# The last expert loop of a four-layer kernel, with the order of its steps changed on three engines

## The edit

The last stage no longer calls the shared helpers but has its own loops, on TensorE, ScalarE and VectorE. The earlier layer's loop still calls the helpers, and the instructions of the last stage are the same ones; only their order changes. TensorE: the old order of a round i is transposes of pair i + 2, gate and up of i + 1, down product of i; the new one is gate and up of i + 1, down product of i, transposes of i + 2. ScalarE: the old order is copy of i + 2, tanh of i + 1; the new one is tanh of i + 1, copy of i + 2. VectorE: the old order is hidden rows of i + 1, weighted rows of i; the new one is weighted rows of i, hidden rows of i + 1.

```diff
@@ -2835,9 +2835,45 @@
                 if 2 * i % GROUP3 == 0:
                     pe.wait_ge(s_expert[2 * i // GROUP3], 16 * (F3_W0 + 1))
 
+            def turn_rows(i):
+                for e in (2 * i, 2 * i + 1):
+                    pe.wait_ge(s_xg[e % XSLOTS], 16 * (GATHERED3 + e // XSLOTS + 1))
+                pe.wait_ge(s_gT_out, TURNED3 + i - 1)
+                for k in range(2):
+                    for c in range(C):
+                        ins = pe.transpose(gT_ps[i % 2][:, k, c, :], xg[:, (2 * i + k) % XSLOTS, c * P:(c + 1) * P], ident[:, :])
+                ins.then_inc(s_gT, 1)
+
+            def gate_up(i):
+                weights_ready(pe, i)
+                pe.wait_ge(s_gT_out, TURNED3 + i + 1)
+                pe.wait_ge(s_hid3, FIRST3 + i - 1)
+                for k in range(2):
+                    for a in range(2):
+                        for c in range(C):
+                            at = (2 * c + a) * P
+                            ins = pe.matmul(gu3_ps[i % 2][:, k, a, :], f3_w[:, 2 * i + k, at:at + P], xgT[:, i % 2, k, c, :],
+                                            start=(c == 0), stop=(c == C - 1))
+                ins.then_inc(s_gu3, 1)
+
+            def down(i):
+                pe.wait_ge(s_hid3, FIRST3 + i + 1)
+                pe.wait_ge(s_y3, 2 * (FIRST3 + i - 1))
+                for k in range(2):
+                    ins = pe.matmul(dn3_ps[i % 2][:, k, :], hid3[:, i % 2, k, :], f3_w[:, 2 * i + k, 2 * D:3 * D],
+                                    start=True, stop=True)
+                ins.then_inc(s_dn3, 1)
+
             pe.wait_ge(s_f3_dve, ROWS)
-            pairs_tensor(pe, FIRST3, TURNED3, GATHERED3, 0, PAIRS3, xg, xgT, hid3, None,
-                         lambda i, k: f3_w[:, 2 * i + k, :], weights_ready)
+            turn_rows(0)
+            turn_rows(1)
+            gate_up(0)
+            for i in range(PAIRS3):
+                if i + 1 < PAIRS3:
+                    gate_up(i + 1)
+                down(i)
+                if i + 2 < PAIRS3:
+                    turn_rows(i + 2)
 
         def l3_ffn_scalar(act, turns):
             act.wait_ge(s_f3_load, 16 * 4)
@@ -2849,7 +2885,25 @@
             act.activation(is_high.rearrange("p t e h -> p (t e h)"), is_high.rearrange("p t e h -> p (t e h)"),
                            ACT.Copy, scale=at_plus_1).then_inc(s_f3_act, 1)
 
-            pairs_scalar(act, FIRST3, TURNED3, 0, PAIRS3, xgT, act3)
+            def turn_out(i):
+                act.wait_ge(s_gT, TURNED3 + i + 1)
+                act.wait_ge(s_gu3, FIRST3 + i - 1)
+                act.activation(xgT[:, i % 2, :, :, :].rearrange("p e c s -> p (e c s)"),
+                               gT_ps[i % 2].rearrange("p e c s -> p (e c s)"), ACT.Copy).then_inc(s_gT_out, 1)
+
+            def tanh(i):
+                act.wait_ge(s_gu3, FIRST3 + i + 1)
+                act.wait_ge(s_hid3, FIRST3 + i - 1)
+                act.activation(act3[:, i % 2, :, :], gu3_ps[i % 2][:, :, 0, :], ACT.Tanh, scale=0.5).then_inc(s_tanh3, 1)
+
+            turn_out(0)
+            turn_out(1)
+            tanh(0)
+            for i in range(PAIRS3):
+                if i + 1 < PAIRS3:
+                    tanh(i + 1)
+                if i + 2 < PAIRS3:
+                    turn_out(i + 2)
 
         def l3_ffn_vector(dve, st):
             spread = lambda v, n: v.to_broadcast([P, NT, n])
@@ -2921,7 +2975,21 @@
                     dve.tensor_scalar(y3[:, e % YSLOTS, :], dn3_ps[i % 2][:, k, :], xg[:, e % XSLOTS, D + e:D + e + 1], None,
                                       ALU.mult).then_inc(s_y3, 1)
 
-            pairs_vector(dve, FIRST3, PAIRS3, act3, hid3, rows_out)
+            def hidden(i):
+                dve.wait_ge(s_tanh3, FIRST3 + i + 1)
+                dve.scalar_tensor_tensor(out=act3[:, i % 2, :, :], in0=act3[:, i % 2, :, :], scalar=1.0,
+                                         in1=gu3_ps[i % 2][:, :, 0, :], op0=ALU.add, op1=ALU.mult).then_inc(s_own3, 1)
+                dve.wait_ge(s_own3, FIRST3 + i + 1)
+                dve.wait_ge(s_dn3, FIRST3 + i - 1)
+                dve.scalar_tensor_tensor(out=hid3[:, i % 2, :, :], in0=act3[:, i % 2, :, :], scalar=0.5,
+                                         in1=gu3_ps[i % 2][:, :, 1, :], op0=ALU.mult, op1=ALU.mult).then_inc(s_hid3, 1)
+
+            hidden(0)
+            for i in range(PAIRS3):
+                dve.wait_ge(s_dn3, FIRST3 + i + 1)
+                rows_out(i)
+                if i + 1 < PAIRS3:
+                    hidden(i + 1)
 
             for h in range(OUT_PARTS):
                 part = slice(h * NT // OUT_PARTS, (h + 1) * NT // OUT_PARTS)
```

## The program it belongs to

```python
def _moe_forward(x, w_cls, bias, w_gate_up, w_down):
    ...
    buf = jnp.zeros((E, CAP, H), xf.dtype).at[ids_s, pos].set(x_exp[order], mode='drop')
    gu = jnp.einsum('ech,ehf->ecf', buf, w_gate_up)
    g, u = jnp.split(gu, 2, axis=-1)
    act = jax.nn.silu(g) * u
    y = jnp.einsum('eci,eih->ech', act, w_down)
    valid = (ids_s < E) & (pos < CAP)
    y_tok = jnp.where(valid[:, None], y[jnp.clip(ids_s, 0, E - 1), jnp.clip(pos, 0, CAP - 1)], 0.0)
    y_exp = jnp.zeros((N, H), xf.dtype).at[order].set(y_tok).reshape(T, K, H)
    routed_out = jnp.einsum('tk,tkh->th', w_r, y_exp)
    out = routed_out * (1.0 + w_z.sum(-1, keepdims=True))
    return out.reshape(x.shape)
...
x = x + jnp.tanh(g_ffn[3]) * _L3_ffn_ref(_layernorm(x, axis=-1), L3_ffn_w_cls, L3_ffn_bias, L3_ffn_w_gate_up, L3_ffn_w_down)
```

## Where the time went without the edit

| | |
|---|---|
| median of 3 runs | 1050.04 us (1041.43 to 1054.94) |
| the profiled execution | 1042.37 us |
| its span in the profile | 1039.4 us |
| TensorE busy | 782.6 us (75%) |
| VectorE busy | 621.3 us (60%) |
| ScalarE busy | 412.7 us (40%) |
| GpSimd busy | 313.4 us (30%) |
| first gather of the loop | 904.74 us |
| last store of the loop issued | 1020.83 us |

### One profiled run, no edit

One profiled execution on the slowest core, in us unless ns is written; L12 is line 12 of the kernel. 1 busy time (PEld: TensorE's weight loads), 2 busy tenths in 40 slices (PEclk: granted clock), 3 DMA queues, 4 the chain that ended last, 5 costly groups with the idle time before them and its releaser, 6 DMA issues.

```text
span 1039.4 us, 15352 instructions
## 1 busy us (share of the span) xinstructions
PE 782.6 (75%) x5375; PEld 545.4 (52%) x5378; DVE 621.3 (60%) x1690; ACT 412.7 (40%) x983; POOL 313.4 (30%) x375
## 2 busy tenths in 40 slices
PE   7898799987999558777798999998964543265560
PEld 4675455566888457654455555554532322164550
DVE  3553766665887464345578797887847775722231
ACT  2441243331211112111868888888935432011110
POOL 2401000002332035526127053441132321167762
PEclk9998999999999779988889999999966655578885
DMA  8500000000000367963000000000048002035445
GB/s 317 158 1 1 0 1 1 1 1 1 1 2 10 136 208 257 270 201 100 8 1 12 2 2 12 2 2 2 2 182 360 0 1 81 20 74 84 78 69 147
DMA packets 30856, 72.86 MB, mean 70 GB/s; under 512 B 6806, under 2 KB 17751, under 8 KB 29404
## 3 DMA queue, kind: packets, MB, share of 16 engines
q1 hardware_dynamic: 22332, 56.67, 15.5%
q0 software_dynamic: 8448, 15.21, 7.6%
HBM read 57.69 MB, written 14.17 MB: 69 GB/s over the span
## 4 chain that ended last, share of the span: by engine, by line
PE 50%; DVE 20%; issue 9%; ACT 8%; DMA 6%; POOL 5%; SPq 1%; DVEq 0%; POOLq 0%; ACTq 0%
PE psum L1883 5%; PE psum L712 4%; PE psum L1384 3%; PE psum L1835 3%; PE psum L1901 3%; PE psum L1861 3%; PE psum L743 2%; PE psum L1121 2%; DMA ffn_region<-in_f_experts_dram 2%; ACT attn_region L1992 2%; DVE attn_region L2069 2%; PE psum L1061 2%; DMA l_sums<-ffn_region,scratch 1%; PE psum L362 1%; POOL scratch L2788 1%
## 5 line engine op out<-in xcount | busy, mean ns | idle before, releaser
L1992 ACT ACTIVATE attn_region<-attn_region 128x256 f32<-128x256 f32 x256 | 126.6, 500 | 5.8 <-DVE attn_region L2074 5.2
L2069 DVE CUSTOM_DVE_ANT_0 attn_region<-psum,attn_region 128x256 f32<-128x256 f32 x256 | 93.1, 420 | 36.1 <-PE psum L1861 32.2
L1883 PE MATMUL psum<-ident,attn_region 128*128 128x128 f32 x640 | 106.9, 291 | 10.0 <-ACT scratch L2005 8.7
L1883 PEld LDWEIGHTS psum<-ident,attn_region 128*128 128x128 f32 x640 | 69.2, 144 | 62.6 <-issue 46.4
L1434 DVE SCALAR_TENSOR_TENSOR scratch<-scratch,psum 128x256 f32<-128x256 f32 x36 | 15.2, 421 | 129.4 <-ACT scratch L1421 129.4
L201 POOL TENSOR_TENSOR ln_rstd<-ln_mv,minus_half 128x2 f32<-128x2 f32 x20 | 14.1, 706 | 234.6 <-DVE ln_mv L185 215.7
L2005 ACT ACTIVATE scratch<-psum 128x512 f32<-128x512 f32 x120 | 69.6, 588 | 21.2 <-PE psum L1883 21.1
L712 PE MATMUL psum<-ffn_region,xT 128*128 128x512 f32 x128 | 61.0, 614 | 0.0
L1783 POOL TENSOR_TENSOR scratch<-attn_region 128x512 f32<-128x512 f32 x16 | 20.4, 1274 | 131.3 <-ACT attn_region L1995 130.1
L2796 POOL DMA_INDIRECT l_sums<-ffn_region,scratch x32 | 50.6, 1580 | 26.1 <-DVE ffn_region L2921 18.8
L1901 PE MATMUL psum<-scratch,attn_region 128*32 128x128 f32 x1024 | 55.2, 288 | 0.9 <-ACT scratch L2011 0.9
(11 more groups left out here) (391 smaller groups left out, 1856.3 us busy)
## 6 DMA issues: line engine op xcount, KB each, us to landing
ffn_region<-in_f_experts_dram SPq DMA_DIRECT2D x33, 384.0 KB, 5.3
attn_region<-in_f_experts_dram SPq DMA_DIRECT2D x4, 3072.0 KB, 20.3
l_expert_rows<-prob SPq DMA_DIRECT2D x16, 256.0 KB, 4.7
ffn_region<-in_f_w_dram SPq DMA_DIRECT2D x1, 2048.0 KB, 11.9
attn_region<-in_l_wo_dram SPq DMA_DIRECT2D x1, 2048.0 KB, 20.5
attn_region<-in_l_w_dram SPq DMA_DIRECT2D x1, 1536.0 KB, 6.5
ffn_region<-in_f_gate_dram SPq DMA_DIRECT2D x1, 1408.0 KB, 6.0
attn_region<-in_l_w_dram SPq DMA_DIRECT2D x4, 256.0 KB, 5.5
```

Source lines behind the costliest of these rows:

```text
L1883: ins = pe.transpose(l2_pt_ps[n % 2][:, t * P:(t + 1) * P], probs[:, t, g * P:(g + 1) * P], ident[:, :])
L1992: ins = act.activation(ps, ps, ACT.Exp, bias=l2_neg[:, u % 2, r, g:g + 1], accum_out=l2_sum[:, j, h:h + 1])
L2069: st.mark(dve.tensor_tensor_reduce(out=l2_prob[:, u % 2, g, r * S:(r + 1) * S], in0=l2_sc[g][:, r * S:(r + 1) * S], in1=l2_mask[:, b % 2, ...
```

## Forecast, written ahead of the run

GpSimd was taken to set the loop's pace, 3.18 us an expert. Losing six waits (8.8 us) and an earlier first store (0.8 us) made 9.6 us less, 1040.4 us; predicted 1040 us, range 1030 to 1049.

## On the chip

Run time went down by 0.72%.

| | before | after |
|---|---|---|
| median of 20 runs | 1049.38 us (1037.02 to 1055.01) | 1040.12 us (1030.38 to 1045.45) |
| ratio, 95% interval | | 0.9928 (0.9902 to 0.9955) |
| the profiled execution | 1042.37 us | 1045.09 us |
| its span | 1039.4 us | 1043.3 us |
| span start to first gather of the loop | 904.74 us | 917.67 us |

A forecast was written before the change was run, and what follows sets the result against it.

The forecast's parts named there:

- The main cause: On TensorE, transposes released by a late gather, then gate and up, stood ahead of the down product that GpSimd's stores wanted.
- the 2.83 us: TensorE's gate and up in the old order, 2.83 us between the transposes and the down product.
- The six waits in the middle: GpSimd's stores at every fourth expert waited for VectorE's weighted rows; all six waits should go, 8.8 us.
- The first store, 0.8 us earlier: The loop's first store no longer stands behind one set of transposes and the next pair's hidden rows, an estimated 0.8 us.
- The tail: The last eight stores hang on each other's landing and keep their length, 15.9 us from first issue to last.
- What was added: On TensorE, one pair's transposes, ScalarE's copy, gate and up and down product in one line: 5.7 us expected, at most 6.5.
- The way to a slower kernel: TensorE's line, with store landings awaited ahead of hidden rows, takes 7.6 us a pair; about 1060 us; slower by over 2%: 0.02.
- The sum: Whole kernel: 9.6 us less, or 1040.4 us; within 2%: 0.94.
- the theories: Follow-up readings of the store waits: gathers late at the transposes, against VectorE's order, the old order itself, or any gather wait.

## Looking back

### Why the prediction was right, and where one term was not

**The main cause.** GpSimd issues one row store and one row gather for each expert, and these 3.19 us set the pace of the loop. In the old order TensorE ran, for each pair, the transposes of two pairs ahead, then gate and up of the next pair, and only then the down product whose rows the next store needed. The transposes waited for a gather that GpSimd had issued only three experts before that store. From the gather's issue to the store's it took 8.63 us (966.77 to 975.40 in the trace), while GpSimd alone would have been there after 7.67 (0.99 for the gather itself, 0.30 ahead of the next store, and two rounds of 3.19). So it stood still for the difference, 0.96 us above the 0.30 us of any issue, and for 0.96 to 2.29 us at every fourth store.

Why at every fourth store, and not at every second, can be read from two rounds that follow each other in the trace before. The rows from 973.15 on, but for the one at 974.65, are those of the second, which ends without a wait:

```profile
966.77 0.99 POOL L2788 DMA_INDIRECT scratch<-l_rows,scratch  x1 [0.30 <-DVE ffn_region L2921]
969.69 1.09 PE L1363 MATMUL psum<-ident,scratch 128*128 128x128 f32 x4 [4.15 <-issue]
970.57 2.83 PE L1384 MATMUL psum<-scratch,attn_region 128*128 128x128 f32 x16
973.15 0.99 POOL L2788 DMA_INDIRECT scratch<-l_rows,scratch  x1 [0.30 <-issue]
974.65 0.87 DVE L2921 TENSOR_SCALAR ffn_region<-psum,scratch 128x256 f32<-128x256 f32 x2
976.14 0.63 PE L1363 MATMUL psum<-ident,scratch 128*128 128x128 f32 x4 [1.88 <-issue]
976.61 1.95 PE L1384 MATMUL psum<-scratch,attn_region 128*128 128x128 f32 x16
979.81 0.87 DVE L2921 TENSOR_SCALAR ffn_region<-psum,scratch 128x256 f32<-128x256 f32 x2
```

In the first TensorE had stood idle for 4.15 us and ran at a granted clock of 0.62 from the transposes to the down product; gather to rows took 7.88 us. In the second it had stood idle for 1.88 us only and ran at 1.00; gather to rows took 6.66 us, and with the 0.75 us from rows to store that fits into 7.67. It is so in all of the middle: the six rounds ahead of a wait had an idle time of 4.0 to 6.2 us, a clock of 0.50 to 0.62 and a way of 7.88 to 9.20 us, and the five between them 0.2 to 1.9 us, 1.00 and 6.58 to 6.69 us. So the old order fell behind only where the wait for the gather went together with a lowered clock (0.50 throughout, or a half clock that rose to the full one on the way). The prediction took the 2.83 us as the price of gate and up, without the clock in it. With VectorE's new order alone the six rounds ahead of a wait ran at 0.50 to 0.56 too. No run here changed the clock alone.

The new order takes the late gather out of that way. From the first store to store 24 the loop took 85.40 us before and 76.60 after, 24 times GpSimd's pace. With TensorE's and ScalarE's new order alone that stretch also took 76.60 us, with VectorE's alone 83.89. With the old order kept, but every gather issued 6.4 us earlier through two more buffers, the six waits for rows were gone as well, and up to store 22 the loop took 70.27 us where the new order took 70.21: that names lateness of the gather, not the order, as what had to be removed. And with the down product left behind the transposes, but gate and up (2.83 us) taken out of the way from gather to rows, the stretch took 76.58 us.

**The six waits in the middle, 8.8 us.** That these waits would all go was forecast as 8.8 us and measured as 8.80. This was read off the old timeline: GpSimd's pace from its own rows, the waits above it from the idle times, and the new room of one pair, 6.4 us, against waits of at most 2.6 us. In the trace after, the rows of experts 14 and 15 are begun 5.4 us before their store goes out.

**The first store, 0.8 us earlier.** The prediction had the first store no longer stand behind one set of transposes and one pair's hidden rows. This is the term that did not come out. The first store came 15.21 us after the first gather instead of 14.83, so 0.38 us later, not 0.8 earlier. What was left out is TensorE's clock. It enters the loop at 1.2 GHz (granted 0.50), after a stretch of light work (busy for 41.9 of the 104 us up to 904 in the trace before, granted 0.56), and rises to 2.4 GHz within the first products. In the trace before it rose 9.6 us after the first gather, and in the trace after 12.1 us, so that the 32 gate and up products of the first two pairs took 5.86 us after against 2.86 + 1.95 before. One-microsecond windows of the trace after show the rise (start:end, length, busy us of TensorE, its weight loads, VectorE, ScalarE and GpSimd, then the granted clock, the DMA share and GB/s):

```profile
927.00:928.00 1.00, 1.00 (x7) 1.00 (x6) 0.00 (x0) 0.00 (x0) 0.53 (x1) 0.50 0.49 129
928.00:929.00 1.00, 1.00 (x7) 1.00 (x7) 0.00 (x0) 0.00 (x1) 0.00 (x0) 0.50 0.55 148
929.00:930.00 1.00, 1.00 (x7) 1.00 (x7) 0.55 (x2) 0.38 (x1) 0.00 (x0) 0.60 0.00 0
930.00:931.00 1.00, 1.00 (x11) 1.00 (x11) 0.29 (x1) 0.00 (x0) 0.00 (x0) 1.00 0.00 0
```

And of the trace before:

```profile
913.00:914.00 1.00, 1.00 (x7) 1.00 (x7) 0.00 (x0) 0.32 (x1) 0.69 (x2) 0.50 0.28 101
914.00:915.00 1.00, 1.00 (x9) 1.00 (x9) 0.00 (x0) 0.00 (x0) 0.61 (x1) 0.81 0.56 148
915.00:916.00 1.00, 1.00 (x11) 1.00 (x11) 0.21 (x1) 0.57 (x2) 0.00 (x0) 1.00 0.56 155
```

The moment of the rise is not the change's doing. The run with only VectorE's new order, which has the old order on TensorE, also rose 12.1 us after its first gather, and its first store came at 15.64 us; the run with only TensorE's and ScalarE's new order rose after 10.4 us, and its first store came at 14.72. At one and the same rise, 12.1 us, the new order on TensorE and ScalarE thus gave 15.64 - 15.21 = 0.43 us. VectorE's part can be read between the first down product and its weighted rows: 1.42 us with the old order there (917.39 to 918.81 in the trace before) and 1.07 with the new one (931.04 to 932.11 in the trace after), 0.35 us less. Together that is 0.78 us, so the change gave what was forecast for it, and the clock took more than that back. An estimate from the same traces: gate and up of one pair take 3.78 us at a granted 0.50 and 2.05 at 1.00, so a rise 2.5 us later costs some 1.1 us, and 1.1 less 0.78 is near the 0.38 measured. The Trainium skill, page "TensorE: Matmul & The Clock Gate", section "What's actually happening", says that the number of slow matmuls at the start differs from run to run of one kernel. No kernel here has two traces to show that; over the six kernels, with the same instructions ahead of the loop, the rise came 9.6 to 12.1 us after the first gather.

**The tail keeps its length.** Forecast as unchanged at 15.9 us; it went from 15.86 to 15.64. There each store waits for the landing of the store of two before it. The chain of waits after shows it:

```profile
1011.37 4.14 DMA l_sums<-ffn_region,scratch
1015.55 0.69 issue
1016.24 3.61 DMA l_sums<-ffn_region,scratch
1019.88 0.49 DVE ffn_region L2975
1020.58 3.80 DMA l_sums<-ffn_region,scratch
1024.43 0.47 issue
1025.12 3.78 DMA l_sums<-ffn_region,scratch
```

Each link is a landing of 3.6 to 4.1 us, and no compute engine but VectorE for 0.49 us is in it.

**What was added.** Transposes, copy, gate and up and down product now stand in one line, estimated at 5.7 us a pair and at most 6.5. What the line takes went by the clock. The first such round, at the full clock and with its gathers issued long before, took 4.04 us (931.04 to 935.08), inside GpSimd's 6.4. The way to a slower kernel, a line of 7.6 us a pair, did not come about. At a half clock the line alone took 7.06 us (953.78 to 960.84, granted 0.52), over the bound of 6.5 and over GpSimd's 6.38 for a pair, since its gate and up took 3.78 us and not 2.83. With the wait for a gather ahead of it that round took 8.56 us from one down product to the next (950.56 to 959.12), the longest in the middle. Its rows were still 3.94 us ahead of their store, and the rounds at the full clock made the time good.

**The sum.** Forecast 9.6 us less, 1040.4. The loop of the profiled execution gave 8.64: 8.80 in the middle, 0.22 in the tail, and 0.38 lost before the first store. The medians gave 9.3 and the ratio 7.5 (4.7 to 10.3), so the sum lies inside the interval, and the time of 1040.12 us is the predicted one. It was added up from 1050.04 us, the median of three runs, which lay 0.7 us above the median of twenty. That the two medians differ by more than the loops is within what the runs of one kernel spread, 18 us before and 15 after; part of the closeness is luck.

### What to carry to other kernels

Where an engine works at its own pace and only now and then waits, take its bare pace from its rows and add up what the waits hold above it: that is all that a new order can give, and here the six waits held 8.84 us by the rows and their loss gave 8.80. Then compare two numbers, not two orders: how long it is from the issue of a load to the use that the pacing engine waits for, and how long that engine takes from the one to the other by itself. Take the first at the clock that the engine's own wait leaves it: here the way from gather to rows was 6.6 us at the full clock and 7.9 to 9.2 where part or all of it ran at the half. If the first is longer, it makes no difference whether the load is issued earlier or work is moved from behind it, as two buffers more brought store 22 to within 0.06 us of where the new order has it, counted from the first store.

### What the hardware showed

- In the middle of the loop an indirect store with addition costs GpSimd 1.59 us and an indirect gather 0.99, each with 0.30 us ahead of it, and from the first gather to the issue of the last store, 63 of the 64, they hold it for 80.59 us before and after, while the DMA share in the middle went from 0.48 to 0.53. The Trainium skill, page "DMA: Bandwidth & Descriptors", section "SWDGE vs HWDGE vs iDMA", says that for a DMA issued from GpSimd software there builds the descriptors, and that adding during a DMA is to be had there only. GpSimd's busy time of 1.59 and 0.99 us for each DMA agrees with the first; no run here tried the addition from another engine.
- With the same instructions ahead of it, TensorE's clock rose between 9.6 and 12.1 us after the first gather in the six traces. With the same order on TensorE and ScalarE (the whole change, and that part alone) a rise 1.7 us later went with a first store 0.49 us later, although the first of the two has its rows one step earlier on VectorE, which is worth 0.35 us.
- In the old order TensorE stood idle for 4.0 to 6.2 us ahead of the transposes of every second round, and the granted clock was 0.50 to 0.62 from these to the down product; in the rounds between, with 0.2 to 1.9 us idle, it was 1.00. Gate and up took up to 3.62 us in the first kind and 1.95 in the second.
- The way to the first gather, the same instructions in all six kernels, took from 904.74 to 917.67 us. In these six traces, one of each kernel, that spread is larger than the whole effect of the change; the stretch from the first store to store 24, alike to 0.02 us in the three kernels with gate and up moved ahead of the transposes, is what tells the theories apart.
